# A four-layer graph network: projecting node blocks in pairs, and preparing the histogram's columns inside the first gather walk

## The edit

- The first projection, `project(..., "hop1")`, becomes `project_pairs`: a round copies, turns and multiplies 14 node blocks as seven pairs of 2 x 64 columns, against a 128 x 32 matrix that holds W1 twice on its diagonal. Seven rounds without a hardware loop replace 14 rounds in a loop of seven. TensorE turns round m before it multiplies round m - 1. The matrix is cleared by GpSimd and loaded by two DMAs in `constants`.
- The nine whole-column operations of `before_hop1` go. In the first walk, seven of the eight groups of a loop body each begin with one VectorE operation on 32 columns (`histogram_columns`).
- The last node block of `hop1` and of `nodes2` is stored by an indirect DMA of GpSimd, the other 97 by the SyncE queue as before.

```diff
@@ constants()
+                    sp.wait_ge(s.pool, 1)
+                    load(sp, w1_twice[0:F, 0:H], W1)
+                    load(sp, w1_twice[F:P, H:2 * H], W1)
...
+                    run(nc.gpsimd.memset(w1_twice[:, :], 0.0))
...
+                    run(nc.gpsimd.iota(last_rows[:, :].bitcast(I32), [[1, 1]], base=(NB - 1) * P,
+                                       channel_multiplier=1))
@@
+        def project_pairs():
+
+            pairs_a_round = 7
+            rounds = NB // (2 * pairs_a_round)
+            turned_to = [pa[:, 0:pairs_a_round * P],
+                         sums[:, :, :].rearrange("p s f -> p (s f)")[:, 0:pairs_a_round * P]]
+            result = [pb[:, 0:2 * pairs_a_round * H], hist[:, 0:2 * pairs_a_round * H]]
...
+                        nc.gpsimd.tensor_copy(copied[m % 2].rearrange("p (b f) -> p b f", f=F),
+                                              xcur[:, m * 2 * pairs_a_round:(m + 1) * 2 * pairs_a_round, 0:F],
+                                              ).then_inc(s.pair_in, 1)
...
+                    def multiply(m):
+
+                        pe.wait_ge(s.pair_copied, m + 1)
+                        if m >= 2:
+                            pe.wait_ge(s.pair_out, m - 1)
+                        for c in range(pairs_a_round):
+                            last = nc.tensor.matmul(result[m % 2][:, c * 2 * H:(c + 1) * 2 * H],
+                                                    turned[m % 2][:, c * P:(c + 1) * P], w1_twice[:, :],
+                                                    start=True, stop=True)
+                        last.then_inc(s.pair_mm, 1)
+
+                    for m in range(rounds):
+                        pe.wait_ge(s.pair_in, m + 1)
+                        if m >= 2:
+                            pe.wait_ge(s.pair_copied, m - 1)
+                        for c in range(pairs_a_round):
+                            last = nc.tensor.matmul(turned_to[m % 2][:, c * P:(c + 1) * P],
+                                                    copied[m % 2][:, c * P:(c + 1) * P], ident[:, :],
+                                                    start=True, stop=True)
+                        last.then_inc(s.pair_turned, 1)
+                        if m >= 1:
+                            multiply(m - 1)
+                    multiply(rounds - 1)
...
@@ sum_by_lane(), VectorE
                         for k in range(0, BODY, GROUP):
                             if k % RING == 0:
                                 blocks_of = block_numbers(mybir.EngineType.DVE, i * BODY + k)
+                            if kind == "weighted" and k < 7 * GROUP:
+                                histogram_columns(dve, i * BODY, k // GROUP, prepared_due)
                             dve.wait_ge(s.matmuls, i * BODY + (RING + base + k))
@@
+        def histogram_columns(dve, at, g, due):
+
+            lo, hi, sq = (scratch[:, bass.ds(at + t * S, BODY)] for t in range(3))
+            lanes, source, weight = (col[:, bass.ds(at, BODY)] for col in (lane_col, src_col, w_col))
+            dve.wait_ge(s.prepared, due)
+            if g == 0:
+                made = nc.vector.tensor_tensor(sq, weight, weight, ALU.mult)
...
+            if g == 3:
+                made = nc.vector.tensor_scalar(lo.bitcast(I32), source, 1.0, None, ALU.mult)
...
+            if g == 6:
+                made = nc.vector.scalar_tensor_tensor(lo, hi, -float(P), source, ALU.mult, ALU.add)
+            made.then_inc(s.prepared, 1)
+            dve.reg_add(due, due, 1)
+
         def before_hop1():
 
...
-                    run(nc.vector.tensor_scalar(hi, lane_col[:, 0:S], -0.5, None, ALU.is_gt))
-                    run(nc.vector.tensor_scalar(lo, lane_col[:, 0:S], P - 0.5, None, ALU.is_lt))
-                    run(nc.vector.tensor_tensor(lo, lo, hi, ALU.mult))
-                    run(nc.vector.tensor_tensor(sq, w_col[:, :], w_col[:, :], ALU.mult))
-                    run(nc.vector.tensor_tensor(sq, sq, lo, ALU.mult))
-                    run(nc.vector.tensor_copy(lo.bitcast(I32), src_col[:, 0:S]))
-                    run(nc.vector.tensor_scalar(hi.bitcast(I32), lo.bitcast(I32), 7, None, ALU.arith_shift_right))
-                    run(nc.vector.tensor_copy(hi, hi.bitcast(I32)))
-                    run(nc.vector.scalar_tensor_tensor(lo, hi, -float(P), src_col[:, 0:S], ALU.mult, ALU.add))
...
+                @block.gpsimd
+                def _(pool):
+                    pool.indirect_dma_start(
+                        out=d.hop1, out_offset=bass.IndirectOffsetOnAxis(ap=last_rows[:, 0:1], axis=0),
+                        in_=acc[:, NB - 1, 0:H], in_offset=None).then_inc(s.last_stored[0], 16)
+                    pool.wait_ge(s.last_stored[0], 16)
 
                 @block.sync
                 def _(sp):
-                    sp.dma_start(d.hop1.rearrange("(b p) f -> p b f", p=P), acc[:, :, 0:H]).then_inc(s.stored, 16)
+                    sp.dma_start(d.hop1[0:(NB - 1) * P, :].rearrange("(b p) f -> p b f", p=P),
+                                 acc[:, 0:NB - 1, 0:H]).then_inc(s.stored, 16)
@@ before_scores(): the last block of nodes2 in the same way
```

More of the change, by code:

```diff
@@ L169, in build @@
         zeros = sb("zeros", [P, P])
+        last_rows = sb("last_rows", [P, 1], U32)
+        w1_twice = sb("w1_twice", [P, 2 * H])
         hist_lo = onehot2
@@ L239, in build @@
         s.bond_scores_in = [sem(f"bond_scores_in{h}") for h in range(2)]
+        s.pair_in, s.pair_turned, s.pair_copied, s.pair_mm, s.pair_out = (
+            sem(f"pair_{what}") for what in ("in", "turned", "copied", "mm", "out"))
+        s.prepared = sem("prepared")
+        s.last_stored = [sem(f"last_stored{t}") for t in range(2)]
         s.lanes_x_in = sem("lanes_x_in")
@@ L634, in _ @@
                             dve.wait_ge(s.proj_mm, i * 2 + (base + r + 3))
[L635 to L638, removed]
                             if kind == "gcn":
@@ L643, in _ @@
                                 nc.vector.tensor_copy(acc[:, at, 0:F], got).then_inc(s.proj_out, 1)
+        def project_pairs():
[4 more added lines that the diff above has]
+            result = [pb[:, 0:2 * pairs_a_round * H], hist[:, 0:2 * pairs_a_round * H]]
+            copied = [bcast_flat[:, r * pairs_a_round * P:(r + 1) * pairs_a_round * P] for r in range(2)]
+            turned = [bcast2_flat[:, r * pairs_a_round * P:(r + 1) * pairs_a_round * P] for r in range(2)]
+            with nc.Block() as block:
+                @block.gpsimd
+                def _(pool):
+                    for m in range(rounds):
+                        if m >= 2:
+                            pool.wait_ge(s.pair_turned, m - 1)
+                        nc.gpsimd.tensor_copy(copied[m % 2].rearrange("p (b f) -> p b f", f=F),
+                                              xcur[:, m * 2 * pairs_a_round:(m + 1) * 2 * pairs_a_round, 0:F],
+                                              ).then_inc(s.pair_in, 1)
+                @block.tensor
+                def _(pe):
+                    def multiply(m):
[7 more added lines that the diff above has]
+                        last.then_inc(s.pair_mm, 1)
+                    for m in range(rounds):
+                        pe.wait_ge(s.pair_in, m + 1)
+                        if m >= 2:
+                            pe.wait_ge(s.pair_copied, m - 1)
[7 more added lines that the diff above has]
+                    multiply(rounds - 1)
+                @block.scalar
+                def _(act):
+                    for m in range(rounds):
+                        act.wait_ge(s.pair_turned, m + 1)
+                        if m >= 2:
+                            act.wait_ge(s.pair_mm, m - 1)
+                        nc.scalar.copy(turned[m % 2], turned_to[m % 2]).then_inc(s.pair_copied, 1)
+                @block.vector
+                def _(dve):
+                    for m in range(rounds):
+                        at = slice(m * 2 * pairs_a_round, (m + 1) * 2 * pairs_a_round)
+                        dve.wait_ge(s.pair_mm, m + 1)
+                        nc.vector.tensor_tensor(
+                            acc[:, at, 0:H], result[m % 2].rearrange("p (b f) -> p b f", f=H),
+                            dinv[:, at].unsqueeze(2).to_broadcast([P, 2 * pairs_a_round, H]),
+                            ALU.mult).then_inc(s.pair_out, 1)
@@ L753, in _ @@
                             dve.sem_inc(s.bond_stored[half], 16)
+                    if kind == "weighted":
+                        dve.sem_inc(s.prepared, 1)
+                        prepared_due = dve.alloc_register("prepared_due")
+                        dve.reg_mov(prepared_due, 1)
                     with dve.Fori(0, ITS) as i:
@@ L1464, in _ @@
                     n.act += 1
+        def histogram_columns(dve, at, g, due):
[4 more added lines that the diff above has]
+                made = nc.vector.tensor_tensor(sq, weight, weight, ALU.mult)
+            if g == 1:
```

(40 more changed lines are left out.)

## The program it belongs to

```python
x = layernorm(x + segment_sum(x[src] * edge_weight[:, None], dst))       # layer 0

deg = segment_sum(ones, dst); dinv = rsqrt(deg)                          # layer 1, two convolutions
h = x @ W1                                                               # 64 -> 16
z = segment_sum(h[src] * dinv[src] * dinv[dst], dst) + b1
recon = segment_sum((z @ W2)[src] * dinv[src] * dinv[dst], dst) + b2
x = layernorm(x + recon)
...
sq = segment_sum(edge_weight * edge_weight, src)                         # layer 3: the norm by source
ea = edge_weight / max(sqrt(sq), 1e-12)[src]
...
```

## Where the time went without the edit

| what | before |
|---|---|
| time, median of 3 | 24020.56 us |
| profiled execution: its time, its span | 24016.01 us, 24014.2 us |
| POOL busy | 18015.5 us (75%) |
| PE busy | 12727.9 us (53%) |
| DVE busy | 11247.7 us (47%) |
| ACT busy | 3853.0 us (16%) |
| gathers of x, first walk (L684) | x3328, 3140.1 us busy |
| first gather of `hop` | 4495.0 us |
| store of `nodes2` issued (L1562) | 13003.7 us |

### Profiler output for the unedited kernel

How to read it: one execution, slowest core, us unless ns; L and a number is a source line. 1 busy time by engine, 2 the same in 40 slices (tenths; PEclk the granted TensorE clock), 3 DMA queues, 4 the chain that set the end, 5 groups by cost and what they waited for, 6 DMA issues and landing times. The chain is left out here.

```text
span 24014.2 us, 310159 instructions
## 1 busy us (share of the span) xinstructions
PE 12727.9 (53%) x55406; PEld 11950.0 (50%) x55407; DVE 11247.7 (47%) x36555; ACT 3853.0 (16%) x15462; POOL 18015.5 (75%) x16791
## 2 busy tenths in 40 slices
PE   2333333577777753333333777777734444444443
PEld 2333333577777743333333777777634444444443
DVE  4555555566666655555555666666631111111112
ACT  1222222000000000000000444444411111111111
POOL 6777777577777777777775777777568888888886
PEclk6555555555555555555555555555555555555555
DMA  3222222100000012222223444444345555555555
GB/s 56 54 53 53 53 53 53 38 7 7 7 7 7 7 37 58 59 59 58 59 59 61 107 107 107 108 108 107 80 76 87 87 86 86 87 86 87 88 86 85
DMA packets 2287870, 1542.25 MB, mean 64 GB/s; under 512 B 1826456, under 2 KB 1962136, under 8 KB 2287352
## 3 DMA queue, kind: packets, MB, share of 16 engines
q1 hardware_dynamic: 1343034, 1131.80, 17.0%
q0 software_dynamic: 908032, 396.14, 16.9%
q10 hardware_dynamic: 36288, 9.94, 0.2%
HBM read 1397.31 MB, written 138.94 MB: 64 GB/s over the span
## 5 line engine op out<-in xcount | busy, mean ns | idle before, releaser
L684 POOL DMA_INDIRECT rows<-hop,idx x6656 | 6307.3, 948 | 2091.0 <-issue 2088.6
L1334 POOL DMA_INDIRECT scattered<-rows,idx x3328 | 5258.9, 1580 | 1088.3 <-issue 885.9
L834 PE MATMUL sums<-rows,onehot 128*128 128x16 f32 x13312 | 3133.9, 376 | 3618.1 <-DMA rows<-hop,idx 3563.1
L834 PEld LDWEIGHTS sums<-rows,onehot 128*128 128x128 f32 x13312 | 2963.7, 328 | 3903.5 <-DVE acc L797 2693.5
L684 POOL DMA_INDIRECT rows<-nodes,idx x3328 | 3201.6, 962 | 1132.9 <-issue 1084.4
L684 POOL DMA_INDIRECT rows<-in_x,idx x3328 | 3140.1, 944 | 1065.9 <-issue 911.8
L797 DVE TENSOR_TENSOR acc<-acc,sums 128x16 f32 (+1 forms) x9984 | 1883.1, 189 | 4282.0 <-PE sums L834 2980.9
L1374 PE MATMUL pa<-side,onehot 128*128 128x65 f32 x6656 | 1630.5, 424 | 3248.6 <-ACT side L1420 3248.5
L1374 PEld LDWEIGHTS pa<-side,onehot 128*128 128x128 f32 x6656 | 1486.3, 328 | 3383.7 <-ACT side L1420 1823.0
L1358 DVE TENSOR_TENSOR onehot<-bcast,src_col 128x512 f32<-128x512 f32 x832 | 576.1, 692 | 5244.9 <-PE pa L1374 5244.9
L834 PE MATMUL sums<-side,onehot 128*128 128x65 f32 x6656 | 1613.8, 421 | 2566.7 <-ACT side L713 2468.0
(11 more groups left out here) (253 smaller groups left out, 12642.5 us busy)
## 6 DMA issues: line engine op xcount, KB each, us to landing
bcast<-lane SPq DMA_DIRECT2D x833, 512.0 KB
bcast<-src_rows SPq DMA_DIRECT2D x832, 512.0 KB, 4.6
onehot<-in_edge_attr SPq DMA_DIRECT2D x3328, 32.0 KB
rows<-hop,idx POOLq DMA_INDIRECT x6656
scratch<-in_edge_attr SPq DMA_DIRECT2D x3328, 32.0 KB
rows<-in_x,idx POOLq DMA_INDIRECT x3328
rows<-nodes,idx POOLq DMA_INDIRECT x3328
scattered<-rows,idx POOLq DMA_INDIRECT x3328, 3.3
```

Of the source, the lines that this page charges most:

```text
L684: pool.indirect_dma_start(out=rows[:, k % RING, 0:width], out_offset=None, in_=table, in_offset=bass.IndirectOffsetOnAxis(ap=idx[:, k:k + ...
L834: nc.tensor.matmul(sums[:, j % SUMS, 0:width], onehot[:, j % (2 * GROUP), :], of, start=True, stop=True).then_inc(s.matmuls, 1)
L1334: pool.indirect_dma_start(out=d.scattered[t], out_offset=bass.IndirectOffsetOnAxis(ap=idx[:, k:k + 1], axis=0), in_=rows[:, k % RING, 0:FX ...
```

## Forecast, written ahead of the run

It took GpSimd's gathers to bound the first walk and single stages the stretch behind it, TensorE limiting the projection. Savings of 22 and 12 us with small terms summed to 33, less 2 back: 23989 us, between 23973 and 24010.

## On the chip

Run time stayed within half a per cent, down by 0.2%.

| what | before | after |
|---|---|---|
| time, median of 18 runs each | 24019.74 us | 23971.99 us |
| span of the profiled execution | 24014.2 us | 23966.8 us |
| first copy of the projection to the store of `hop1` | 53.15 us | 25.10 us |
| store of `hop1` to the first gather of it | 26.77 us | 13.13 us |
| store of `nodes2` to the first gather of it | 44.0 us | 43.0 us |

The ratio is 0.998, with a 95% interval from 0.9974 to 0.9986: 48 us less, 0.20%, and between 34 and 62 us. The prediction of 23989 us (23973 to 24010) lies 17 us above the measured time, and its range missed it by 1 us.

A forecast was written before the change was run, and what follows sets the result against it.

The forecast's parts named there:

- The walk has room on VectorE: First gather walk: 728 added VectorE operations, perhaps 0.2 to 0.4 us each, fit into its 1131.6 us wait for TensorE's sums.
- disturbed gathers: First gather walk: 2 us given back for gathers that the added VectorE operations might disturb.
- I take 31 us: Projection behind the first walk: it lasts 31 us in place of 53, saving 22.
- half the rounds are left: Projection: fourteen rounds of transposes and fourteen of products become seven and seven.
- start and end: Projection: included with seven times 3.4 us to give 29 us.
- a falling clock: Projection: if the clock drops for part of it, 35 us instead of 29; 31 was taken.
- a pair costs no more: Projection: a pair's transposes and products cost about what a single block's do; with seven rounds, 29 us.
- A product no longer waits for the copy just ahead of it: Projection, TensorE: products stop waiting for the preceding copy; part of the stage's saving of 22 us.
- The store sets the end: Behind the projection: without the column preparation's 24.5 us, the store of about 12 us sets the end, saving 12.
- At most 1 us: Stores of `hop1` and `nodes2`: GpSimd storing the last block is worth at most 1 us at either place.
- The loads ahead of the walk: Ahead of the first walk: two more loads cost about 1 us.
- the forecast's 31: Whole kernel: net saving, 33 us less with 2 us back for gathers that VectorE might disturb.

## Review

### Why the prediction was wrong

The main cause of the faster time is the paired projection: it cut TensorE's instructions in that stage from 392 to 196 and the stage from 53.15 to 25.10 us. With single blocks put back alone the stage took 56.40 us, and with single blocks in the new order 50.27 us. The second cause is the column preparation taken out from behind the projection: from the store of `hop1` to its first gather it took 13.13 us in place of 26.77, and 26.80 again when those operations alone were put back. The intervals of the end times are too wide to size either part, so the stages in the traces carry this account.

- **"The walk has room on VectorE": right.** An added operation took 0.18 to 0.20 us, where the forecast assumed 0.2 to 0.4 with its register work. GpSimd issued its gathers at 1.248 us before and after, and VectorE's wait for sums fell from 1131.6 to 999.5 us. The 2 us that the forecast added for disturbed gathers did not appear.
- **"I take 31 us" for the projection, saving 22: the step that failed.** That half the rounds are left was right, the size of the term was not: the stage took 25.10 us and saved 28.05. The forecast took 3.4 us for a round, and the round was 3.12. It took 5 us for start and end, and they were 3.3 (25.10 less seven rounds). And it took 2 us for a falling clock, which did not fall once it had risen: the granted clock was 0.91 over the whole stage, the start included. The 3.4 us are about the sum of a round's transposes and products, which overlap: before, two rounds took 6.43 us from start to start, 3.2 each. That a pair costs no more could be told in part from the weight loads of before: a load of 64 rows by 128 columns lasted 187 ns, and a pair's load of 128 rows by 128 columns then lasted 192 ns. The Trainium skill, "TensorE: Matmul & The Clock Gate", section "LDWEIGHTS (loading the stationary operand)", says that a load costs by its columns and not by its rows; this case agrees on the rows, and a load of 128 rows by 64 columns lasted less, 137 ns, though not half.
- **"A product no longer waits for the copy just ahead of it": misread.** Before, TensorE did two rounds of transposes and then two of products, and at the granted clock of 1.00 it waited only 0.17 us ahead of the products. With single blocks in the new order a round took 3.33 us against 3.2 us before.
- **"The store sets the end" behind the projection: right, with 13.64 us saved where 12 were forecast.** The forecast took 12 us for the store, and SyncE waited 10.3 us for it.
- **"At most 1 us" for GpSimd's store of the last block: right.** With both stores whole again it was worth nothing at `hop1` and 0.1 to 0.8 us at `nodes2`. The loads ahead of the walk cost 0.9 us at its first gather (205.5 to 206.4 us).

With the measured stages the sum would have been 42 us and the time about 23978 us, inside the range. Of the 11 us between this sum and the forecast's 31, 6 are the projection's, 2 those for disturbed gathers, 1.6 the column preparation's. The 5.4 us beyond 42, without which the time would not have left the range, lie mostly in later walks that the change does not touch, and their cause stays open. Over six traces the scatter walk ran from 6277.9 to 6311.6 us and the second and third walks from 8357.7 to 8377.0 us, with unchanged instructions, so this rest can't be told from their spread; the interval of the timed ratio, 34 to 62 us, holds 42 as well.

### What to carry to other kernels

When a stage is a train of small matmuls, count its weight loads: two blocks side by side, against a block-diagonal matrix, halved the loads here, and a round of seven pairs took 3.12 us where one of seven single blocks took 3.2. Work between two long stages can move into the stage before if an engine there has idle time in every round; read that from the wait that shrinks and from the pace of the engine that sets the stage, not from busy shares. It brings only the part of its length that nothing else covers: 13.6 of 24.2 us here, since the store ran beside it. And a gain of 40 us in 24000 is read from its own stages: walks with unchanged instructions moved by up to 34 us between traces.

### What the runs showed of the hardware that was not expected

**A DMA that GpSimd issued beside a long VectorE operation lasted until that operation was over.** The store of the last `nodes2` block in the changed kernel, beside the VectorE operation that started just ahead of it (timeline):

```profile
12960.23 6.69 DVE L1639 TENSOR_TENSOR acc<-xcur,v_rows 128x6272 f32<-128x6272 f32 x1
12960.47 7.31 POOL L1653 DMA_INDIRECT nodes<-xcur,last_rows  x1 [73.56 <-DVE xcur L1642]
```

The same kind of store at `hop1`, with VectorE idle, lasts 1.00 us. Here it lasts 7.31 us and ends 0.86 us after VectorE's operation on two inputs does; in the three further traces with this store it lasted 7.31 us as well. With the column operations put back it lasted 3.29 us beside two operations of 1.89 us on whole columns, and ended 0.12 us after the second. The 0.18 us operations in the first walk did no such thing: the gathers there had a median of 944 ns and a longest of 965. The Trainium skill, "SBUF — State Buffer", section "Who interferes with whom", says that GpSimd and VectorE share a port pair and that, for some operations, the one that takes it first blocks the other for a whole instruction; the long stores agree with that. The same section reports that a `tensor_tensor` of VectorE did not stall a DMA; here the store of 7.31 us ran beside one, and the measurement decides. That the ports are the cause was not isolated by a run. The long store cost nothing that showed: the stretch at `nodes2` took 35.5 to 36.2 us with it, and 36.3 us with that store back on SyncE.

**TensorE's clock fell while the engine was busy throughout.** Before the change the granted clock was 1.00 from 4422.0 to 4434.5 us with TensorE busy for all of it, and 0.53, nearly the lower level of 1.2 GHz, from 4436.9 to 4442.7 us, busy again for all of it; a round of seven transposes went from 1.69 to 3.25 us. The windows view of before (length, busy time and instructions of TensorE, weight loads, VectorE, ScalarE and GpSimd, granted clock, DMA share, GB/s):

```profile
4422.00:4434.50 12.50, 12.50 (x111) 12.10 (x111) 1.10 (x4) 3.60 (x4) 2.24 (x4) 1.00 0.00 0
4436.90:4442.70 5.80, 5.80 (x29) 5.65 (x28) 0.27 (x1) 0.90 (x1) 0.56 (x1) 0.53 0.00 0
```

It fell again when the old projection was put back. It did not fall in the new order without a hardware loop, neither with pairs (1.00 from 4420 to 4440 us) nor with single blocks (1.00 for 41.5 us). What in the old projection, its order or its loop, lets it fall was not isolated.
